# A four-layer graph attention stack: which engine empties PSUM, where set-up and epilogue stand, and how the score row is spread

## Chip, cores and metric

One core of a Trainium2 chip. The metric is the device time of one execution, in microseconds (us). PE is TensorE, DVE is VectorE, ACT is ScalarE, POOL is GpSimd, SP is SyncE, which issues the DMAs.

## The reference

Four layers over the same 4096 nodes, 64 features and a 4096 x 4096 adjacency; each ends with a residual and a layer norm:

```python
Wh = h @ W                                  # layer 2 has no W
e = (Wh @ a1)[:, None] + (Wh @ a2)[None, :]
e = leaky_relu(e, alpha)                    # alpha 0.2, 0.01, 0.01, 0.2
scores = jnp.where(adj > 0, e, -9e15)
h_prime = softmax(scores, axis=1) @ Wh
x = layernorm(x + elu(h_prime))             # layer 2 without elu
```

## The kernel before

A score is leaky_relu(s + d), with s of the row's node and d of the column's. Its exponential is one of two products of a row factor and a column factor, by the sign of s + d. So the kernel never forms the exponentials of 4096 x 4096 scores: it forms two 0/2 matrices in fp8, the positive edges (s + d > 0 and adjacent) and the negative edges, and multiplies each with the values (features times column factor, high and low part in fp16).

**Tiling.** A layer has WG = 4 groups of 1024 rows. A group runs over 16 chunks c; a chunk is CT = 2 tiles of 128 columns. Per chunk:
- `steps` (ACT, L1048; one tile in eight on DVE, L1338): for 1024 rows, is s + d below zero? One instruction per tile, ring of 4 chunks. It reads `srow`, the s of the group's 1024 rows spread over all 128 partitions, scaled by K.
- `edges` (DVE): positive half L1365 (steps xor a constant, and mask), negative half L1370 (steps and mask). A ring of four halves: the positive half of chunk c waits until PE has used that of chunk c-2.
- `products` (PE, L955): 16 matmuls for the positive half, 16 for the negative, into PSUM banks 0 to 2 and 3 to 5.

**A group's epilogue** runs during the next group. `evacuate` (ACT, L1098, ahead of ACT's work after chunk 1) copies the positive sums to SBUF, three instructions, one per bank. `combine_sums` (DVE, L605, after chunk 0) adds the negative sums, eight instructions. PE may start the next group's positive products once a bank is copied, the negative ones once it is combined. Then come quotient (DVE, four instructions), exponential (ACT), residual (DVE), squares (ACT), variance (DVE), a power on POOL (L665) and the normalisation (DVE, L671). The constants `..._AT` say after which chunk each stands; `..._SOON` are for group 0 and group 3.

**Set-up of the next layer** runs in between too: PE transposes a finished group of x (L856), ACT copies (L1111), PE projects (L863), ACT copies the projections (L1020). Group w is set up in group w + 1; the last one, the late set-up, in group 0 of the next layer. The row of the next group is spread by eight transposes of a column (PE, L870, after chunks 1 and 4) and two copies (ACT, L1129, after chunks 3 and 6).

**Layer 0** also loads the adjacency (int32, 64 MB) and turns it into the fp8 mask (DVE, L1208, 128 instructions of 128 x 1024), which stays in SBUF.

Every engine has its own order, written out in the code; they meet through semaphores only.

## Time and profile before

| | |
|---|---|
| median of 3 runs | 736.27 us (736.2 to 736.61) |
| profiled execution | 735.87 us, of which span 734.1 us |
| busy | PE 596.4 (81%), DVE 607.4 (83%), ACT 583.3 (79%), POOL 39.2 (5%) |
| granted TensorE clock, mean | 0.96 of full speed |

The span is from the first instruction to the last; the rest of the time lies around it. Busy times are unions, so overlapping instructions of one engine count once. The adjacency comes in during the first 215 us or so.

### The profile page before, as it was taken

The page shows a single profiled execution, that of the slowest core. Times are in us where ns is not written, and L with a number is a line of the kernel's source. Part 1 is how long each engine was busy: PE and PEld are TensorE (multiplying, and loading weights), DVE is VectorE, ACT ScalarE, POOL GpSimd, SP SyncE. Part 2 cuts the span into 40 slices and gives each one's busy share as a digit, 9 for nine tenths or more (in the row PEclk, how much of TensorE's full clock was granted, in tenths as well). Part 3 has the DMA queues.
Part 4 walks back from the last instruction along what each step waited for, and adds up shares of the span by engine and source line. Part 5 has one row for each costly group of instructions (what it writes and reads, how often), then busy time and mean ns, then how long its engine had stood idle before and what let it go on. Part 6 is the DMA issues. An engine that isn't in the chain of part 4 may idle for free.

```text
span 734.1 us, 20158 instructions
## 1 busy us (share of the span) xinstructions
PE 596.4 (81%) x8696; PEld 554.2 (75%) x8696; DVE 607.4 (83%) x1187; ACT 583.3 (79%) x697; POOL 39.2 (5%) x22
## 2 busy tenths in 40 slices
PE   3577888778786798979796888979897888989890
PEld 2576778667675798979695778979797888979790
DVE  2899999999989788687879788687779778788974
ACT  1787886879779787888888797888888896989960
POOL 0000010020200100000010100000010100000010
PEclk9789999999999999999999999999998999999996
DMA  5999999898740000000000000000000000000000
GB/s 135 411 409 393 325 310 371 317 341 306 260 163 1 2 2 1 3 1 3 1 2 2 2 2 1 3 1 3 1 2 2 2 1 2 17 2 16 2 16 17
DMA packets 27948, 70.68 MB, mean 96 GB/s; under 512 B 11472, under 2 KB 11472, under 8 KB 27856
## 3 DMA queue, kind: packets, MB, share of 16 engines
q1 hardware_dynamic: 27856, 69.37, 26.4%
q8 instruction: 69, 1.13, 0.6%
q14 instruction: 23, 0.19, 0.1%
HBM read 68.31 MB, written 1.05 MB: 94 GB/s over the span
## 4 chain that ended last, share of the span: by engine, by line
DVE 31%; PE 27%; ACT 22%; issue 9%; DMA 4%; POOL 4%; SPq 2%; POOLq 0%; DVEq 0%; ACTq 0%
PE ps L955 22%; ACT steps L1048 18%; DVE edges L1365 7%; DVE mask L1208 7%; DVE edges L1370 6%; DMA stage<-in_adjT_dram 4%; POOL small L665 4%; DVE sums L605 4%; DVE steps L1338 2%; PE ps L1002 1%; PE ps L863 1%; PE ps L969 1%; DVE stage L1284 1%; ACT sums L1098 1%; ACT srow L1129 1%
## 5 line engine op out<-in xcount | busy, mean ns | idle before, releaser
L955 PE MATMUL ps<-vals,edges 128*128 128x130 f16 x8192 | 525.0, 222 | 101.9 <-DVE edges L1365 76.9
L955 PEld LDWEIGHTS ps<-vals,edges 128*128 128x128 fp8e4 x8192 | 489.1, 97 | 137.7 <-DVE edges L1365 73.1
L1048 ACT ACTIVATE steps<-srow,cols 128x1024 fp8e4<-128x1024 f32 x464 | 495.6, 1139 | 0.0
L1365 DVE SCALAR_TENSOR_TENSOR edges<-steps,mask 128x512 uint32<-128x512 uint32 x256 | 176.2, 688 | 46.1 <-PE ps L955 19.9
L1370 DVE TENSOR_TENSOR edges<-steps,mask 128x512 uint32<-128x512 uint32 x256 | 175.8, 687 | 1.8 <-PE ps L955 1.1
L665 POOL TENSOR_TENSOR small<-small,halfneg 128x8 f32<-128x8 f32 x16 | 38.5, 2409 | 685.6 <-DVE small L658 685.6
L1208 DVE TENSOR_SCALAR mask<-mask 128x1024 fp8e4<-128x1024 int32 x82 | 56.4, 690 | 0.6 <-DMA mask<-in_adjT_dram 0.6
L1129 ACT ACTIVATE srow<-ps 128x512 f32<-128x512 f32 x30 | 17.9, 596 | 49.0 <-PE ps L870 48.8
L605 DVE SCALAR_TENSOR_TENSOR sums<-ps,cols,sums 128x130 f32<-128x130 f32 x128 | 34.8, 347 | 14.7 <-ACT sums L1098 14.5
L1338 DVE TENSOR_SCALAR steps<-srow,cols 128x1024 fp8e4<-128x1024 f32 x48 | 35.9, 748 | 0.1
L1208 DVE TENSOR_SCALAR mask<-stage 128x1024 fp8e4<-128x1024 int32 x46 | 31.8, 691 | 3.4 <-DMA stage<-in_adjT_dram 3.2
L1098 ACT COPY sums<-ps 128x390 f32<-128x390 f32 (+1 forms) x48 | 18.1, 448 | 14.2 <-PE ps L955 14.2
L1020 ACT COPY proj<-ps 128x264 f32<-128x264 f32 x32 | 11.0, 381 | 21.4 <-PE ps L863 21.1
L671 DVE SCALAR_TENSOR_TENSOR x<-sums,small 128x512 f32<-128x512 f32 x16 | 11.0, 690 | 15.5 <-POOL small L665 15.5
L1111 ACT COPY shared<-ps 128x512 f32<-128x512 f32 x12 | 7.0, 586 | 18.5 <-PE ps L856 18.5
L870 PE MATMUL ps<-ident,proj 128*128 128x128 f32 x128 | 19.8, 281 | 0.0
L969 PE MATMUL ps<-hsum,tiny 1*128 1x195 f32 (+1 forms) x96 | 18.3, 321 | 0.0
L1284 DVE TENSOR_TENSOR stage<-proj,cols 128x260 f32<-128x260 f32 x48 | 17.6, 425 | 0.6
L1269 DVE SCALAR_TENSOR_TENSOR vals<-vals,stage 128x520 f16<-128x520 f16 x24 | 16.7, 696 | 0.0
L1081 ACT ACTIVATE vals<-stage 128x520 f16<-128x520 f32 x24 | 15.0, 625 | 2.0 <-DVE stage L1284 2.0
L969 PEld LDWEIGHTS ps<-hsum,tiny 1*128 1x128 f32 x96 | 15.2, 183 | 1.8
L856 PE MATMUL ps<-ident,x 128*128 128x128 f32 x64 | 12.0, 318 | 5.3 <-DVE x L671 4.0
(78 smaller groups left out, 247.2 us busy)
## 6 DMA issues: line engine op xcount, KB each, us to landing
mask<-in_adjT_dram SPq DMA_DIRECT2D x82, 512.0 KB, 6.5
stage<-in_adjT_dram SPq DMA_DIRECT2D x46, 512.0 KB, 6.1
x<-in_x_dram SPq DMA_DIRECT2D x4, 256.0 KB, 4.3
out_dram<-x SPq DMA_DIRECT2D x8, 128.0 KB, 2.1
wall<-in_W_dram SPq DMA_DIRECT2D x6, 16.0 KB, 2.0
sums<-in_a_dram SPq DMA_DIRECT2D x4, 0.5 KB, 2.0
sums<-in_WT_dram SPq DMA_DIRECT2D x3, 16.0 KB, 2.0
```

The source lines that it names most:

```text
L605: nc.vector.scalar_tensor_tensor(m.sums[:, b, :], m.ps[:, N_BANK + j, n * 2 * F:(n + 1) * 2 * F], us[:, g * WB + b:g * WB + b + 1], m.sums ...
L665: nc.gpsimd.tensor_tensor(m.deviation, m.square_sum, m.halfneg[:], ALU.pow).then_inc(e.rstd_ready, 1)
L955: last = nc.tensor.matmul(sums, m.edges[:, slot, u, b * P:(b + 1) * P], vals[:, t, part::2, :], start=t == 0 and n == 0, stop=t == NB - 1, ...
L969: nc.tensor.matmul(m.ps[:, P_BANK + j, 0:n * 2 * F].rearrange("p (n f) -> p n f", n=n)[:, :, 0:F], m.tiny[0:1, :].to_broadcast([1, P]), m. ...
L1048: last = nc.scalar.activation(m.steps[:, c % TRING, u, :], m.srow[:, g % 2, :], ACT.Relu, scale=-1.0, bias=d_column(g, last_layer)[:, t:t ...
L1098: nc.scalar.copy(m.sums[:, b:b + n, :].rearrange("p b n -> p (b n)"), m.ps[:, P_BANK + j, 0:n * 2 * F]).then_inc(epi.positive_read, 1)
L1129: nc.scalar.activation(m.srow[:, (g + 1) % 2, half * GN:(half + 1) * GN], m.ps[:, SPREAD_BANK, :], ACT.Copy, scale=K).then_inc(srow_ready, 1)
L1208: nc.vector.tensor_scalar(m.mask[:, g, t, :, :].rearrange("p h n -> p (h n)"), stage_of(n), 0, EDGE, ALU.is_gt, ALU.mult, saturate=False). ...
L1284: last = nc.vector.tensor_tensor(values32(k, first)[:, :, c * F:(c + 1) * F], m.proj[:, t, H_COL:], col[:, t].unsqueeze(2).to_broadcast([P ...
L1338: last = nc.vector.tensor_scalar(m.steps[:, c % TRING, u, :], m.srow[:, g % 2, :], d_column(g, last_layer)[:, t:t + 1], EDGE, ALU.is_lt, A ...
L1365: nc.vector.scalar_tensor_tensor(edges32[:, slot], steps32[:, tslot], EDGE_WORD, mask, ALU.bitwise_xor, ALU.bitwise_and).then_inc(edges_re ...
L1370: nc.vector.tensor_tensor(edges32[:, slot + 1], steps32[:, tslot], mask, ALU.bitwise_and).then_inc(edges_ready, 1)
```

## The change

1. **Evacuation.** In layers 1 to 3 DVE copies the positive sums itself, after chunk 0; only the very last group keeps the ACT copies. The first bank is combined there, the second after the positive edges of chunk 1, the third after its negative edges. The epilogue can now stand between the two halves of a chunk's edges (`finish` at c - 0.5).
2. **Positions.** Quotient, exponential, residual and the rest move by a chunk or two, set-up copies and transposes too; `low_part` of the late values is spread over odd chunks.
3. **Rows.** From the second group of layer 1 on, SP writes the s of a group to DRAM and reads it back to all partitions; PE's transposes and ACT's copies of it go. The row is no longer scaled by K; ACT scales inside its step, DVE has plain columns beside the scaled ones.
4. **Layer 0.** In chunks 2, 5, 8 and 11 the negative edges are not formed. PE multiplies the mask itself (byte 192, which is -2.0 in fp8) and the positive edges with the slope values, whose sign is turned: -(mask - positive) times -(value). That is 32 matmuls in the place of 16, and one DVE instruction less.

```diff
-EDGE_BYTE = 64.0
+EDGE_BYTE = 192.0
+WHOLE = {True: (2, 5, 8, 11), False: ()}
+HALVES = {first: [(c, part) for c in range(NC) for part in range(2) if part == 0 or c not in WHOLE[first]]
+          for first in (True, False)}
...
-EVACUATE_AT, COMBINE_AT = 1, 0
-QUOTIENT_AT, EXP_AT, ELU_AT, SQUARE_AT, VARIANCE_AT, NORM_AT = 1, 4, 4, 7, 7, 8
-QUOTIENT_SOON, EXP_SOON, ELU_SOON, SQUARE_SOON, VARIANCE_SOON, NORM_SOON = 1, 3, 3, 5, 5, 6
-TRANSPOSE_AT, XT_AT, PROJECT_AT, PROJ_AT = 10, 12, 12, 14
-TRANSPOSE_SOON, XT_SOON, PROJECT_SOON, PROJ_SOON = 6, 8, 8, 9
+EVACUATE_AT = 1
+QUOTIENT_AT, EXP_AT, ELU_AT, SQUARE_AT, VARIANCE_AT, NORM_AT = 2, 5, 5, 8, 8, 10
+QUOTIENT_SOON, EXP_SOON, ELU_SOON, SQUARE_SOON, VARIANCE_SOON, NORM_SOON = 1, 3, 2.5, 4, 4, 5
+TRANSPOSE_AT, XT_AT, PROJECT_AT, PROJ_AT = 9, 14, 12, 15
+TRANSPOSE_SOON, XT_SOON, PROJECT_SOON, PROJ_SOON = 4, 7, 6, 9
...
+def evacuate(copy, eng, m, e, k):
+
+    if k >= 1:
+        eng.wait_ge(e.x_ready, k)
     for j, blocks in enumerate(BANK_BLOCKS):
+        eng.wait_ge(e.positive_in_psum, k * 3 + j + 1)
+        b, n = blocks[0], len(blocks)
+        copy(m.sums[:, b:b + n, :].rearrange("p b n -> p (b n)"), m.ps[:, P_BANK + j, 0:n * 2 * F]
+             ).then_inc(e.positive_read, 1)
...
+            for r in range(WG + 1, L * WG):
+
+
+                l, g = (r - 2) // WG, (r - 2) % WG
+                sp.wait_ge(proj_ready, r - WG + 1)
+                sp.dma_start(row_dram[r % 2].rearrange("(b p) -> p b", p=P),
+                             m.proj[:, r % WG * WB:(r % WG + 1) * WB, S_COL],
+                             allow_slow_non_contiguous=True).then_inc(row_out, 16)
+                sp.wait_ge(row_out, 16 * (r - WG))
+                sp.wait_ge(step_act, (r - 1) * NC)
...
+                sp.dma_start(m.srow[:, r % 2, :], row_dram[r % 2:r % 2 + 1, :].to_broadcast([P, WN])
+                             ).then_inc(srow_ready, 16)
...
+                    if whole:
+
+
+                        half, n = b // GB, b % GB
+                        nc.tensor.matmul(sums, m.mask[:, g, t, half, n * P:(n + 1) * P], vals[:, t, part::2, :],
+                                         start=False, stop=False, skip_group_check=True)
...
-                nc.vector.tensor_scalar(m.mask[:, g, t, :, :].rearrange("p h n -> p (h n)"), stage_of(n),
-                                        0, EDGE, ALU.is_gt, ALU.mult, saturate=False).then_inc(masked, 1)
+                nc.vector.tensor_scalar(mask8[:, g, t, :, :].rearrange("p h n -> p (h n)"), stage_of(n),
+                                        0, EDGE_BYTE, ALU.is_gt, ALU.mult).then_inc(masked, 1)
...
+            def finish(l, g, at, first, soon):
+
+
+                k, w = l * WG + g - 1, (g - 1) % WG
+                x = m.x[:, w * WB:(w + 1) * WB, :]
+                if at == 0 and g == 1:
+                    dve.wait_ge(u_ready, l + 1)
+                if first and at == 0:
+                    combine_sums(nc, dve, m, epi, k, w, us, (0, 1, 2))
+                if not first and at == 0:
+                    evacuate(nc.vector.tensor_copy, dve, m, epi, k)
+                    combine_sums(nc, dve, m, epi, k, w, us, (0,))
+                if not first and at in (0.5, 1):
+                    combine_sums(nc, dve, m, epi, k, w, us, (int(at * 2),))
+                if at == (QUOTIENT_SOON if soon else QUOTIENT_AT):
+                    quotient(nc, dve, m, epi, k, x)
```

What the engines do at three places, first of before and then of the change (the changed file has other line numbers).

VectorE at the border of groups 1 and 2 of layer 1 (`sums<-ps,cols,sums` is combine_sums, the four rows with `small` and `pcur` the quotient), before:
```order
L605 SCALAR_TENSOR_TENSOR sums<-ps,cols,sums 128x130 x8
L1338 TENSOR_SCALAR steps<-srow,cols 128x1024
L1365 SCALAR_TENSOR_TENSOR edges<-steps,mask 128x512
L1370 TENSOR_TENSOR edges<-steps,mask 128x512
L615 SCALAR_TENSOR_TENSOR sums<-sums 128x8x65
L618 RECIPROCAL small<-sums 128x8
L621 TENSOR_TENSOR sums<-sums,small 128x8x64
L624 SCALAR_TENSOR_TENSOR sums<-sums,pcur,x 128x8x64
L1365 SCALAR_TENSOR_TENSOR edges<-steps,mask 128x512
L1370 TENSOR_TENSOR edges<-steps,mask 128x512
L1365 SCALAR_TENSOR_TENSOR edges<-steps,mask 128x512
```

The same border in the change:
```order
L606 COPY sums<-ps 128x390 x2
L606 COPY sums<-ps 128x260
L618 SCALAR_TENSOR_TENSOR sums<-ps,cols,sums 128x130 x3
L1396 TENSOR_SCALAR steps<-srow,cols 128x1024
L1428 SCALAR_TENSOR_TENSOR edges<-steps,mask 128x512
L618 SCALAR_TENSOR_TENSOR sums<-ps,cols,sums 128x130 x3
L1439 TENSOR_TENSOR edges<-steps,mask 128x512
L618 SCALAR_TENSOR_TENSOR sums<-ps,cols,sums 128x130 x2
L1428 SCALAR_TENSOR_TENSOR edges<-steps,mask 128x512
L1439 TENSOR_TENSOR edges<-steps,mask 128x512
L628 SCALAR_TENSOR_TENSOR sums<-sums 128x8x65
L631 RECIPROCAL small<-sums 128x8
```

Three copies out of PSUM are new, the eight sums stand in three places, and the quotient has moved behind another pair of edges.

ScalarE at the border of groups 2 and 3 of layer 1 (L1098 the evacuation, L1129 the row copies, L631 the exponential, L652 the squares), before:
```order
L1020 COPY proj<-ps 128x4x66 x2
L1048 ACTIVATE steps<-srow,cols 128x1024 x6
L1098 COPY sums<-ps 128x390 x2
L1098 COPY sums<-ps 128x260
L1048 ACTIVATE steps<-srow,cols 128x1024 x3
L1129 ACTIVATE srow<-ps 128x512
L631 ACTIVATE sums<-sums,pcur 128x8x64
L1048 ACTIVATE steps<-srow,cols 128x1024 x4
L652 ACTIVATE sums<-sums 128x8x64
```

The same border in the change (L1109 are the steps, L644 the exponential, L665 the squares):
```order
L1081 COPY proj<-ps 128x4x66 x2
L1109 ACTIVATE steps<-srow,cols 128x1024 x7
L644 ACTIVATE sums<-sums,pcur 128x8x64
L1109 ACTIVATE steps<-srow,cols 128x1024 x2
L665 ACTIVATE sums<-sums 128x8x64
L1109 ACTIVATE steps<-srow,cols 128x1024 x5
L1170 COPY shared<-ps 128x512
```

Evacuation and row copies are gone; seven steps stand between the copied projections and the exponential.

PE in group 0 of layer 2, with the late set-up (L870 spreads a row, L856 transposes x, L863 projects, L1002 sums features; 32 products are a chunk), before:
```order
L955 MATMUL ps<-vals,edges 128x130 x256
L870 MATMUL ps<-ident,proj 128x128 x4
L955 MATMUL ps<-vals,edges 128x130 x96
L870 MATMUL ps<-ident,proj 128x128 x4
L955 MATMUL ps<-vals,edges 128x130 x64
L856 MATMUL ps<-ident,x 128x128 x4
L955 MATMUL ps<-vals,edges 128x130 x64
L863 MATMUL ps<-wpair,shared 128x132 x4
L955 MATMUL ps<-vals,edges 128x130 x128
```

The same stretch in the change, the 288 products ahead of it left out (that is the last chunks of group 3 and chunks 0 to 4):
```order
L911 MATMUL ps<-ident,x 128x128 x4
L1016 MATMUL ps<-vals,edges 128x130 x64
L918 MATMUL ps<-wpair,shared 128x132 x4
L1016 MATMUL ps<-vals,edges 128x130 x192
L1063 MATMUL ps<-proj,one 128x260 x8
L1016 MATMUL ps<-vals,edges 128x130 x64
```

The spreading is gone, the transposes stand after chunk 4 in the place of 6, the projections after 6 in the place of 8.

## Rows read from the trace of the kernel before

**Rows 1.** Windows: us, busy us and instructions of each engine, granted clock, DMA.
```profile
131.00:178.80 47.80, 38.50 (x538) 34.11 (x539) 46.08 (x82) 37.92 (x43) 3.82 (x1) 0.96 0.93 333
...
276.80:315.50 38.70, 34.58 (x547) 32.80 (x543) 30.22 (x55) 33.33 (x38) 1.64 (x1) 1.00 0.01 2
...
315.50:354.40 38.90, 35.17 (x538) 33.68 (x538) 30.40 (x54) 33.68 (x39) 1.64 (x1) 0.96 0.01 2
...
354.40:396.40 42.00, 35.61 (x550) 33.30 (x551) 36.22 (x73) 36.55 (x47) 2.62 (x1) 1.00 0.01 2
...
396.40:442.80 46.40, 37.60 (x543) 34.69 (x541) 37.51 (x81) 37.17 (x47) 2.62 (x1) 1.00 0.01 2
...
644.80:680.30 35.50, 32.70 (x526) 31.15 (x526) 30.29 (x54) 32.43 (x36) 1.64 (x1) 1.00 0.04 9
```
**Rows 2.** Groups of instructions on the page: busy, mean ns, idle before, releaser.
```profile
L1208 DVE TENSOR_SCALAR mask<-mask 128x1024 fp8e4<-128x1024 int32 x82 | 56.4, 690 | 0.6 <-DMA mask<-in_adjT_dram 0.6
...
L1129 ACT ACTIVATE srow<-ps 128x512 f32<-128x512 f32 x30 | 17.9, 596 | 49.0 <-PE ps L870 48.8
```
**Rows 3.** Waits of 240 to 720 us: total us, times, longest.
```profile
PE ps L955 <- DVE edges L1365: 39.8, 46, 2.5
...
DVE cols L1262 <- ACT proj L1020: 11.4, 3, 3.8
```
**Rows 4.** Timeline of 318 to 345 us: start, us, engine, instructions.
```profile
326.15 0.69 DVE L639 SCALAR_TENSOR_TENSOR sums<-sums 128x512 f32<-128x512 f32 x1
...
328.20 0.75 DVE L1338 TENSOR_SCALAR steps<-srow,cols 128x1024 fp8e4<-128x1024 f32 x1
...
328.86 0.69 DVE L1365 SCALAR_TENSOR_TENSOR edges<-steps,mask 128x512 uint32<-128x512 uint32 x1
...
329.47 0.69 DVE L1370 TENSOR_TENSOR edges<-steps,mask 128x512 uint32<-128x512 uint32 x1
...
329.61 7.54 PE L955 MATMUL ps<-vals,edges 128*128 128x130 f16 x128 [0.93 <-DVE edges L1365]
...
331.81 9.45 ACT L1048 ACTIVATE steps<-srow,cols 128x1024 fp8e4<-128x1024 f32 x9
```
**Rows 5.** The chain that ended last, 240 to 420 us: start, us, what.
```profile
267.00 3.56 PE ps L1002 x16
...
274.24 1.07 PE ps L969 x6
...
303.06 0.44 PE ps L856 x4
...
307.19 0.97 PE ps L863 x8
```
**Rows 6.** DMA issues on the page: count, KB each, median us to landing.
```profile
out_dram<-x SPq DMA_DIRECT2D x8, 128.0 KB, 2.1
```
**Rows 7.** Timeline of 640 to 665 us, a border of layer 3.
```profile
644.92 1.43 PE L955 MATMUL ps<-vals,edges 128*128 128x130 f16 x22 [0.23 <-ACT sums L1098]
...
648.30 2.01 PE L955 MATMUL ps<-vals,edges 128*128 128x130 f16 x32 [0.86 <-DVE edges L1365]
...
648.76 0.70 DVE L615 SCALAR_TENSOR_TENSOR sums<-sums 128x520 f32<-128x520 f32 x1
...
651.12 0.68 DVE L1365 SCALAR_TENSOR_TENSOR edges<-steps,mask 128x512 uint32<-128x512 uint32 x1
...
651.87 5.70 PE L955 MATMUL ps<-vals,edges 128*128 128x130 f16 x96 [1.11 <-DVE edges L1365]
```
**Rows 8.** VectorE's groups by form that read PSUM, 0 to 60 us.
```profile
L1238 DVE COPY vals<-ps 128x256 f32<-128x256 f32 x4 | 1.7, 425 | 3.6 <-PE ps L856 3.6
...
L1249 DVE TENSOR_SCALAR srow<-ps 128x1024 f32<-128x1024 f32 x1 | 1.2, 1225 | 0.2 <-PE ps L870 0.2
```
**Rows 9.** Timeline of 410 to 418 us, late set-up of layer 2.
```profile
413.48 2.62 POOL L665 TENSOR_TENSOR small<-small,halfneg 128x8 f32<-128x8 f32 x1 [41.82 <-DVE small L658]
...
416.87 0.66 PE L856 MATMUL ps<-ident,x 128*128 128x128 f32 x4 [0.73 <-DVE x L671]
```

More of the change, by code:

```diff
@@ L798, in dve_steps, with halves_before, group, made @@
             return here if first else (l - 1) * (WG * made(False, NC)) + (WG * made(True, NC) + here)
+        def halves_before(l, first, ends):
+            def group(first):
+                return len(HALVES[first]) - 2 * ends
+            return 0 if first else WG * group(True) + (l - 1) * (WG * group(False))
+        def made(l, g, c, first):
+            turn = g * NC + c
+            if turn < 0:
+                return halves_before(l, first, 0) + 2 * (turn + 1)
+            here = HALVES[first]
+            return halves_before(l, first, 0) + turn // NC * len(here) + sum(n <= turn % NC for n, _ in here)
+        def slot(g, c, part, first):
+            return (g * len(HALVES[first]) + HALVES[first].index((c, part))) % ERING
         def d_column(g, last_layer):
             return dlast if g == WG - 1 and not last_layer else dneg
+        def d_plain(g, last_layer):
+            return dplainlast if g == WG - 1 and not last_layer else dplain
         def setup(g, first, last_layer):
@@ L1077, in split @@
                 if k < EARLY // VT and not first:
-                    act.wait_ge(edges_used, ((l * WG - 1) * (NC - 1) + 2 * k + 2) * 2)
+                    after = min(sum(c > 2 * k + 1 for c, _ in here) - 2 for here in HALVES.values())
+                    act.wait_ge(edges_used, halves_before(l, False, 1) - after)
                     apart(act, l)
@@ L1182, in _ @@
             layers(layer)
[L1183 removed]
+            evacuate(nc.scalar.copy, act, m, epi, L * WG - 1)
             exponential(nc, act, m, epi, L * WG - 1)
@@ L1410, in layer @@
                             steps(l + 1, 0, 0, False, False)
-                        edges(l, g, c, first, more[1:])
+                        positive_edges(l, g, c, first, more[1:])
+                        if not (first and g == 0):
+                            finish(l, g, c - 0.5, first, soon)
+                        negative_edges(l, g, c, first)
+                        if not (first and g == 0):
+                            finish(l, g, c, first, soon)
                         if g == 0 and first:
```

183 lines of the change are left out of this document (93 added, 90 removed).

## The prediction

> **What bounds the kernel now.** I read the table of windows first, each from one start of the sums (L605) to the next. In layer 0 a group lasts 47.8 us and VectorE is busy for 46.1 of them, PE and ScalarE for 38: VectorE is the bound, and it hardly waits for the adjacency (0.6 us ahead of 82 masks) [rows 1, 2]. In the later layers no engine is full: in 38.9 us PE is busy 35.2, ScalarE 33.7, VectorE 30.4 [rows 1]. The groups of instructions say that ScalarE idled 49.0 us ahead of its row copies L1129, released by PE [rows 2]; the waits of the later layers say that PE idles 39.8 us for positive edges, and VectorE 11.4 us for projections that ScalarE copies [rows 3]. So these layers are a ring of three nearly equal engines, and what counts is who is late at a group's border.
>
> The work without any wait comes from a dense stretch; the distance from start to start I call a pitch [rows 4]. PE: 128 matmuls in 7.54, so a chunk of 32 takes 1.885 us. VectorE: 0.61 between the two halves of the edges (I use 0.60), 0.66 from a step to the next, 2.05 for the residual's four instructions. ScalarE: nine steps in 9.45, 1.05 each. PE's other work is 0.44 for four transposes, 0.97 for projections, 3.56 for the feature sums (group 0), 1.07 for the empty rows [rows 5]. So a group of 16 chunks needs 30.2 + 2.5 = 32.65 us of PE; 28 steps on ScalarE are 29.4, with some 2.3 of other work after the change.
>
> **Layer 0.** Removed: 4 groups x 4 chunks = 16 negative-edge instructions (L1370), 0.60 each by pitch: 9.6 us on the engine that is the bound. Added: 256 matmuls with the mask as weights, 64 per group, 64 x 0.0589 = 3.8 us; PE's busy 38.5 of 47.8 [rows 1] becomes 42.3 of 45.4, so VectorE stays the bound. Their cost is between nothing and 3 us per group, where PE's bursts meet the border. PE's transposes now come after its chunk 9, the normalisation after VectorE's chunk 10, so PE stands until 3.1 us after VectorE finished chunk 9; counted on from there (2.83 us for chunk 11 with its 48 matmuls, 1.885 for the others, 0.97 for projections), PE ends the last chunk just as VectorE gets to the sums: 0 to 1 us in three groups. I take 1 us in all. The plain columns, a few instructions under 0.2 us, cost less than 0.5. The masks stay at 690 ns [rows 2]: same input, same count, a one-byte output as before. **Layer 0: -8.6** (-6 to -9.6).
>
> **Later layers, the row.** 22 copies on ScalarE and 88 transposes on PE go, and above all ScalarE's standing still for PE. The rows come by two DMAs: row r is asked for once the steps of group r-2 are over, nearly a group, some 35 us, before its first use. An output piece of 128 KB lands in 2.1 us [rows 6]; if the 4-byte elements double that and the 512 KB of the other take four times as long, it is 13 us. Cost 0; 22 us more would be needed to be seen.
>
> **Later layers, the sums.** I counted one border through, zero being PE's start on chunk 15 of the old group. Before (layer 3; PE idles 0.23 at 644.92, so chunk 15 began at 642.8): PE begins chunk 1 at 5.5 after 0.86 idle, chunk 2 at 9.05 after 1.11 idle, because the quotient's 2.36 us come between [rows 7]. After: three copies out of PSUM on VectorE. 256 elements took 425 ns and 1024 took 1225 [rows 8], 1.04 ns per element: 390 take 565, 260 take 429; less 0.09 of overlap each, 1.29 together (bounds: 1.0 with each at 425 less overlap, 3.4 with each at 1225). VectorE's first edges of the new group end at 0.65; copies until 1.95; the first bank's sums (0.28 each) until 2.8; a step and positive edges to 4.1; the second bank's sums to 4.9. PE, which could start the second bank of chunk 0's negative products at 3.2, idles 1.8 us. Negative edges and the third bank end at 6.1: 0.85 more. Chunk 1 starts at 6.4, a us later than before. But the quotient now comes after chunk 2: PE idles 0.3 ahead of chunk 3 and 0.65 ahead of chunk 6 (the residual stands after chunk 5). Stalls 3.6, the group 32.65 + 3.6 = 36.3. ScalarE, whose exponential waits until 9.8 and squares until 16.2, is never the late one. In layer 3, without set-up, the same count gives 0.75 us less than before's 35.5 [rows 1].
>
> The Trainium skill (Perfetto Trace Analysis, Optimizing Scalar/DVE Operations) speaks against this move: it puts the fixed part of an access to PSUM at about 125 ns on VectorE and 51 on ScalarE. Estimated from that page the three copies would take 1.46 us, so 2 us more over twelve borders than by the rows; no row here shows a copy of this size on VectorE.
>
> **Later layers, set-up moved.** In groups 3 and 0 (the early and the late set-up) the projections come two chunks sooner on PE, and VectorE's wait for them (11.4 us in three [rows 3]) goes. Against that, PE's transposes stand after chunk 4, the normalisation after VectorE's chunk 5, and POOL's power takes 2.62 us there; PE will wait 2.2 to 2.7 us for it, where it waited 0.73 [rows 9]. The residual inside chunk 3 costs PE another 1.0 to 1.7, the quotient after chunk 1 0.8 to 1.4. Group 3: 32.8 + 6.7 = 39.5 (before 42.0). Group 0: VectorE comes to the border 2.1 us late, from the values of the new layer; PE has done chunks 15 and 0 to 4 and the transposes at 22.8 (11.9 of work, the rest stalls), and 24.4 us follow without a stall (ten chunks, 0.97, 3.56, 1.07): 47.2.
>
> A layer: 36.3 + 36.3 + 39.5 + 47.2 = 159.3 against 38.7 + 38.9 + 42.0 + 46.4 = 166.0 [rows 1], -6.7. Twice that, once -2.2 (the late set-up after layer 0), three times -0.75 in layer 3: **-17.8**. Bounds: 0, where the moved waits eat all, and -40, where every later group runs within 1.5 us of PE's own work.
>
> **Sum.** The profiled execution took 735.87 us, 734.1 of them span; less 8.6 and 17.8 it is 709.5, and the median of the runs is 0.4 above that execution: 710.
>
> **Rivals.**
> 1. *The later layers give next to nothing* (chance 0.18). For it: the border gets to chunk 1 a us later, and VectorE, for whose edges PE waits, gets 1.29 us more per border, 15.5 in all. Against: ScalarE's waits for the row copies cannot come back. Layer 0 and perhaps 3 us are left: 720 to 731, middle 725.
> 2. *The later layers are bound by PE alone* (0.15). For it: engines busy 78 to 90% [rows 1], with the 49 us of ScalarE's idle time cut away. Against: the four halves of the ring hold 3.8 us of PE's work, and a border keeps VectorE away for longer. One to 2 us more off each of twelve groups: 686 to 700, middle 692.
> 3. *Slower: masks at one element per cycle* (0.06). The output of the mask instruction becomes an unsigned byte, with conversion. If that costs the doubled rate, an instruction goes from 690 to about 1225 ns, the row at one element per cycle [rows 8]; 128 x 0.535 = 68 us in the layer where VectorE is the bound: 778. It outweighs the gain from 26/128 = 0.2 us per mask on. Against: input and size are the same, and 690 ns for 1024 elements is already with a conversion to one byte.
> 4. *A late row* (0.02): both step engines wait at chunk 0; beyond 22 us of extra latency each us costs eleven, so it decides from 24 to 25 on.
>
> The Trainium skill (VectorE: DVE Perf Modes, where it tells which mode the hardware takes) makes the doubled rate hang on one source and destination in SBUF, not on the output's type; by it rival 3 falls, and the trace's 690 ns agrees for the one-byte output of before.
>
> **Numbers.** The likeliest case (0.55) lies at 700 to 718; 0.04 is left for 731 to 736. To hold 8 in 10 the range takes in most of rivals 1 and 2: 694 to 728. A change within 0.2% (1.5 us), about what a measurement of this kernel tells from none, gets 0.02, slower 0.08, faster 0.90.
>
> **What would show it.** Masks at 0.69; 240 of the 256 negative-edge instructions left; groups of layer 0 near 45.4 with VectorE over 95% busy; copies out of PSUM on VectorE at 0.56; ScalarE idle behind the exponential, not behind PE's transposes; PE waiting for VectorE's sums some 2.6 us per border, and 2 us for the normalisation in groups 3 and 0; groups of 36.3, 36.3, 39.5, 47.2. The prediction is wrong if the later groups stay at 38.7 or fall below 35, or if PE becomes late in layer 0.

## Result and the profile after

The change runs in 729.54 us (median of 4 runs, 728.67 to 731.9), the kernel before beside it in 736.44 (4 runs): ratio 0.9904, 95% interval 0.9882 to 0.9927. It is 6.9 us faster where I had forecast 26, and 1.5 us above my range. The profiled execution took 731.9 us, 730.0 of them span.

The table of windows, from one start of the sums (after the change, of the copies ahead of them) to the next, as in [rows 1] (us, busy us and instructions of PE, its weight loads, VectorE, ScalarE and POOL, granted clock, DMA share, GB/s). Layer 0 groups 2 and 3 (the window that ends where the next group's sums begin), group 0 of layer 1, groups 1, 2, 3 of layer 1, group 0 of layer 2, a group of layer 3:

```profile
128.21:174.86 46.65, 40.66 (x606) 37.93 (x604) 43.92 (x80) 37.77 (x43) 6.23 (x1) 0.96 0.95 340
174.86:231.28 56.42, 42.56 (x608) 40.25 (x605) 42.66 (x85) 40.98 (x49) 3.22 (x1) 0.91 0.50 160
231.28:277.53 46.25, 38.69 (x526) 36.44 (x527) 40.02 (x87) 36.38 (x44) 3.28 (x1) 0.93 0.06 13
277.53:314.42 36.89, 34.51 (x536) 33.58 (x534) 31.86 (x59) 28.77 (x31) 4.48 (x1) 0.95 0.06 16
314.42:350.64 36.22, 33.10 (x533) 31.82 (x531) 31.50 (x58) 31.62 (x34) 4.48 (x1) 1.00 0.07 17
350.64:394.78 44.14, 37.24 (x552) 35.89 (x549) 36.66 (x76) 35.71 (x42) 3.28 (x1) 0.92 0.06 14
394.78:441.02 46.24, 38.54 (x526) 36.28 (x527) 40.02 (x86) 36.38 (x44) 3.27 (x1) 0.93 0.06 13
641.11:675.53 34.42, 31.48 (x521) 30.40 (x519) 31.36 (x58) 30.53 (x31) 4.49 (x1) 1.00 0.04 10
```

| stretch | before | after | forecast |
|---|---|---|---|
| to the first sums of layer 0 | 83.2 | 81.5 | -2.1 |
| layer 0, the three groups behind them | 146.3 | 149.8 | -6.5 |
| later layers, to the last group's sums | 485.4 | 479.4 | -17.8 |
| rest of the span | 19.2 | 19.3 | 0 |

Two kinds of group miss. Group 3 of layer 0 takes 56.4 us (50.7 before, about 48.5 by the forecast). Group 3 of layers 1 and 2 takes 44.1 and 44.0 (42.0 before, 39.5 forecast). Groups 1 and 2 of those layers are near where they were expected: 36.9, 36.2, 36.4 and 37.6, forecast 36.3. Layer 3, of which 2.25 us were forecast in three groups, gives 0.2.

Groups of instructions on the page, which answer to [rows 2] (busy, mean ns of one, idle before):

```profile
L1439 DVE TENSOR_TENSOR edges<-steps,mask 128x512 uint32<-128x512 uint32 x240 | 164.4, 685 | 16.1 <-PE ps L1016 15.5
L678 POOL TENSOR_TENSOR small<-small,halfneg 128x8 f32<-128x8 f32 x16 | 65.0, 4064 | 654.9 <-DVE small L671 654.9
L1266 DVE TENSOR_SCALAR mask<-mask 128x1024 uint8<-128x1024 int32 x82 | 55.7, 685 | 1.6 <-DMA mask<-in_adjT_dram 1.5
...
L1266 DVE TENSOR_SCALAR mask<-stage 128x1024 uint8<-128x1024 int32 x46 | 31.5, 686 | 8.6 <-DMA stage<-in_adjT_dram 8.5
...
L606 DVE COPY sums<-ps 128x390 f32<-128x390 f32 (+1 forms) x36 | 16.4, 510 | 2.8 <-PE ps L1016 2.8
```

The masks take 685 ns, so rival 3 is out; 240 negative-edge instructions are left; a copy out of PSUM on VectorE takes 510 ns in the mean. The three copies of a border and the sums behind them (start, us, what):

```profile
314.42 1.36 DVE L606 COPY sums<-ps 128x390 f32<-128x390 f32 x3
315.70 0.86 DVE L618 SCALAR_TENSOR_TENSOR sums<-ps,cols,sums 128x130 f32<-128x130 f32 x3
```

From 314.42 to 315.70 is 1.28 us, forecast 1.29; the 1.46 estimated from the Trainium skill (Perfetto Trace Analysis, Optimizing Scalar/DVE Operations) were a little high. New are VectorE's 8.5 us of waiting for adjacency loads (3.2 before, the row below) and POOL's power: 4064 ns each, 2409 in the kernel before.

The masks out of the staging slots, kernel before:

```profile
L1208 DVE TENSOR_SCALAR mask<-stage 128x1024 fp8e4<-128x1024 int32 x46 | 31.8, 691 | 3.4 <-DMA stage<-in_adjT_dram 3.2
```

Waits of 240 to 720 us, for [rows 3] (us in total, times, longest):

```profile
ACT sums L644 <- DVE sums L637: 37.9, 12, 5.9
...
PE ps L1016 <- DVE sums L618: 21.4, 28, 1.6
DVE x L684 <- POOL small L678: 18.3, 12, 1.5
DVE edges L1428 <- PE ps L1016: 18.3, 30, 1.7
...
PE ps L911 <- DVE x L684: 11.7, 8, 3.0
```

PE no longer waits 39.8 us for positive edges (6.5 are left), but 21.4 for the sums at the borders, and 11.7 for the normalisation. Its idle time as a whole is the same: in 240 to 700 us PE is busy 403.3 us before and 403.5 after. ScalarE's waiting moved from the row copies to the exponential: 37.9 us.

The timeline of group 3 of layer 1, the place of the forecast 39.5 (start, us, what; in brackets the idle time before it), to be held against [rows 9]:

```profile
364.79 3.28 POOL L678 TENSOR_TENSOR small<-small,halfneg 128x8 f32<-128x8 f32 x1 [26.39 <-DVE small L671]
...
368.10 0.69 DVE L684 SCALAR_TENSOR_TENSOR x<-sums,small 128x512 f32<-128x512 f32 x1 [1.53 <-POOL small L678]
...
368.85 0.83 PE L911 MATMUL ps<-ident,x 128*128 128x128 f32 x4 [2.95 <-DVE x L684]
...
369.47 5.32 PE L1016 MATMUL ps<-vals,edges 128*128 128x130 f16 x64
...
371.45 0.69 DVE L1428 SCALAR_TENSOR_TENSOR edges<-steps,mask 128x512 uint32<-128x512 uint32 x1 [1.46 <-PE ps L1016]
372.99 0.69 DVE L1439 TENSOR_TENSOR edges<-steps,mask 128x512 uint32<-128x512 uint32 x1 [0.84 <-PE ps L1016]
```

VectorE has nothing to do from 366.57 and POOL's power ends 1.50 us after that, at 368.07, though it began at 364.79. PE stood 2.95 us and then did 64 matmuls in 5.32 us, 83 ns each; at the full clock they take 59 [rows 4]. In 370 to 375 us the granted clock was 0.74. VectorE then waits for PE.

The end of the loads in group 3 of layer 0:

```profile
207.37 0.43 SPq L880 DMA_DIRECT2D row_scratch<-proj  x1
...
210.19 0.69 DVE L1439 TENSOR_TENSOR edges<-steps,mask 128x512 uint32<-128x512 uint32 x1
216.35 0.69 DVE L1266 TENSOR_SCALAR mask<-stage 128x1024 uint8<-128x1024 int32 x1 [5.48 <-DMA stage<-in_adjT_dram]
```

SP sends the row's first write right behind the last adjacency load. VectorE then stands 5.48 us for a load, while the DMA engines move 43 GB/s in 210 to 215 us, and nothing from 214 to 216. PE stands 4.69 us behind it.

### The profile page after: what moved, and what is told of

Its sections match the earlier page's. It is cut to its first block, busy times and chain, and to the rows that moved or that the text cites. A ratio compares the mean times of both kernels' runs of the same rounds, so it can differ in the third digit from the quotient of the medians.

```text
span 730.0 us, 20497 instructions
## 1 busy us (share of the span) xinstructions
PE 597.9 (82%) x8864; PEld 567.6 (78%) x8864; DVE 614.9 (84%) x1217; ACT 560.0 (77%) x640; POOL 65.7 (9%) x22
## 4 chain that ended last, share of the span: by engine, by line
DVE 35%; PE 28%; ACT 11%; issue 9%; POOL 7%; DMA 5%; SPq 2%; DVEq 0%; POOLq 0%; ACTq 0%
PE ps L1016 23%; ACT steps L1109 10%; POOL small L678 7%; DVE edges L1428 7%; DVE edges L1439 7%; DVE mask L1266 5%; DVE sums L618 4%; DMA mask<-in_adjT_dram 3%; DMA stage<-in_adjT_dram 2%; DVE steps L1396 2%; PE ps L1063 1%; DVE small L655 1%; DVE stage L1342 1%; DVE vals L1327 1%; DVE sums L652 1%
## 5 line engine op out<-in xcount | busy, mean ns | idle before, releaser
L1016 PE MATMUL ps<-vals,edges 128*128 128x130 f16 x8192 | 536.0, 223 | 80.4 <-DVE edges L1428 33.8
L1016 PEld LDWEIGHTS ps<-vals,edges 128*128 128x128 fp8e4 x8192 | 505.9, 98 | 102.7 <-issue 33.1
L1109 ACT ACTIVATE steps<-srow,cols 128x1024 fp8e4<-128x1024 f32 x464 | 493.2, 1138 | 10.5 <-DVE edges L1439 10.5
L1439 DVE TENSOR_TENSOR edges<-steps,mask 128x512 uint32<-128x512 uint32 x240 | 164.4, 685 | 16.1 <-PE ps L1016 15.5
L678 POOL TENSOR_TENSOR small<-small,halfneg 128x8 f32<-128x8 f32 x16 | 65.0, 4064 | 654.9 <-DVE small L671 654.9
L1266 DVE TENSOR_SCALAR mask<-mask 128x1024 uint8<-128x1024 int32 x82 | 55.7, 685 | 1.6 <-DMA mask<-in_adjT_dram 1.5
L644 ACT ACTIVATE sums<-sums,pcur 128x512 f32<-128x512 f32 x16 | 11.7, 731 | 43.9 <-DVE sums L637 43.8
L1266 DVE TENSOR_SCALAR mask<-stage 128x1024 uint8<-128x1024 int32 x46 | 31.5, 686 | 8.6 <-DMA stage<-in_adjT_dram 8.5
L1013 PE MATMUL ps<-vals,mask 128*128 128x130 f16 x256 | 32.5, 223 | 0.0
L684 DVE SCALAR_TENSOR_TENSOR x<-sums,small 128x512 f32<-128x512 f32 x16 | 11.1, 692 | 24.7 <-POOL small L678 24.7
L1013 PEld LDWEIGHTS ps<-vals,mask 128*128 128x128 fp8e4 x256 | 25.2, 98 | 0.0
L665 ACT ACTIVATE sums<-sums 128x512 f32<-128x512 f32 x16 | 10.2, 640 | 16.1 <-DVE sums L659 16.1
L606 DVE COPY sums<-ps 128x390 f32<-128x390 f32 (+1 forms) x36 | 16.4, 510 | 2.8 <-PE ps L1016 2.8
```

Of the source, the lines that this page charges most:

```text
L678: nc.gpsimd.tensor_tensor(m.deviation, m.square_sum, m.halfneg[:], ALU.pow).then_inc(e.rstd_ready, 1)
L1013: nc.tensor.matmul(sums, m.mask[:, g, t, half, n * P:(n + 1) * P], vals[:, t, part::2, :], start=False, stop=False, skip_group_check=True)
L1016: last = nc.tensor.matmul(sums, lhs, vals[:, t, part::2, :], start=t == 0 and b % 3 == 0, stop=t == NB - 1, skip_group_check=True)
L1109: last = nc.scalar.activation(m.steps[:, c % TRING, u, :], m.srow[:, g % 2, :], ACT.Relu, scale=-K, bias=d_column(g, last_layer)[:, t:t + ...
L1266: nc.vector.tensor_scalar(mask8[:, g, t, :, :].rearrange("p h n -> p (h n)"), stage_of(n), 0, EDGE_BYTE, ALU.is_gt, ALU.mult).then_inc(mas ...
L1439: nc.vector.tensor_tensor(edges32[:, slot(g, c, 1, first)], steps32[:, tslot], mask, ALU.bitwise_and).then_inc(edges_ready, 1)
```

## Experiments

My theory after the traces: separate losses at three places (the row write, PE standing at the early transposes with a lower clock behind it, POOL held up by VectorE). Rival: part 4, or the evacuation on VectorE, costs what is missing. Medians are given beside the kernel before in the same set (736.0 to 736.9); ratios with 95% intervals.

**The first row after the masks.**

```diff
+            sp.wait_ge(masked, WG * NB)
             for r in range(WG + 1, L * WG):
```

> The change, with one wait more: SP sends the first row of layer 1 to DRAM only when the last mask is made. Theory (the 1024 four-byte pieces of the first row get in the way of the last adjacency loads, which were issued just ahead of them and took 9 us to land): VectorE's wait of 5.5 us for the last load in group 3 of layer 0 goes, that group takes about 51.5 in the place of 56.4 us, and the whole is 4 to 5.5 us shorter, near 725. Rival (the loads themselves are late, because the masks free the staging slots late or the DMA engines are full): the wait stays over 4 us, and the whole is within 1 us of the change's 729.5.

Measured 727.21 us (725.88 to 729.45), ratio 0.9870 (0.9850 to 0.9891). VectorE's waits at the end of the loads, and SP's row write:

```profile
207.86 0.69 DVE L1267 TENSOR_SCALAR mask<-stage 128x1024 uint8<-128x1024 int32 x1 [1.89 <-DMA stage<-in_adjT_dram]
...
210.31 0.69 DVE L1267 TENSOR_SCALAR mask<-stage 128x1024 uint8<-128x1024 int32 x1
...
211.03 0.38 SPq L881 DMA_DIRECT2D row_scratch<-proj  x1
```

Groups 2 and 3 of layer 0:

```profile
127.94:173.40 45.46, 39.46 (x612) 36.74 (x610) 43.73 (x79) 38.16 (x44) 6.24 (x1) 1.00 0.96 349
173.40:223.76 50.36, 42.28 (x601) 40.29 (x598) 42.47 (x86) 40.21 (x47) 3.22 (x1) 0.90 0.57 184
```

The last mask no longer waits, the longest wait near the end is 1.89 us in the place of 5.48, and the group takes 50.4: the write was in the way of the loads. (The row's read is no rival: in the change it is issued at 223.26, after the wait.) How so small a write holds a load back is not shown. Only 2.3 us of the 6 arrive at the end. Later groups 0 took 47.2 us in the place of 46.2 at a granted clock of 0.89 (0.93 in the change): part of it goes back there. Group 2 of layer 0, with the same code in both, took 45.5 here at clock 1.00 and 46.65 in the change at 0.96.

**PE's transposes one chunk later.**

```diff
-TRANSPOSE_SOON, XT_SOON, PROJECT_SOON, PROJ_SOON = 4, 7, 6, 9
+TRANSPOSE_SOON, XT_SOON, PROJECT_SOON, PROJ_SOON = 5, 7, 7, 9
```

> The change, with PE's transposes of the early and late set-up behind its chunk 5 in the place of 4, and the projections behind 7 in the place of 6. Theory (PE runs into transposes whose x is not there, stands 3 us, and is then given the lower clock for 5 us): PE's idle time ahead of the transposes in group 3 falls from 2.95 to about 1 us, the 64 matmuls behind them come at 59 ns each in the place of 83, and the four groups 3 and 0 of layers 1 and 2, with group 3 of layer 0, get 1.5 to 2.5 us shorter each: 720 to 724. Rival (VectorE is the late one there anyway, and PE's standing only moves): PE's wait is found again ahead of the edges, and the whole is within 1.5 us of 729.5.

Measured 725.54 us (724.09 to 726.75), ratio 0.9859 (0.9840 to 0.9878). Transposes and the matmuls behind them in group 3 of layer 1, and that group's window:

```profile
365.64 0.66 PE L911 MATMUL ps<-ident,x 128*128 128x128 f32 x4 [0.81 <-DVE x L684]
...
366.25 3.85 PE L1016 MATMUL ps<-vals,edges 128*128 128x130 f16 x64
```

```profile
347.44:388.25 40.81, 34.73 (x552) 32.91 (x549) 36.21 (x76) 34.17 (x40) 3.28 (x1) 1.00 0.06 15
```

PE's wait is 0.81, the 64 matmuls take 3.85 us (60 ns each), and the group 40.8 at clock 1.00. PE's busy time fell from 37.2 to 34.7 us with the same 552 matmuls. The whole gains 4.0 us and not 5.5 to 9.5: the three groups 3 are 3.1 to 3.3 us shorter each, the groups 0 are not (46.5 for 46.2).

**Part 4 undone.**

```diff
-WHOLE = {True: (2, 5, 8, 11), False: ()}
+WHOLE = {True: (), False: ()}
```

> The change without its part 4: in layer 0 too every chunk has its negative edges. Theory (part 4 gives VectorE about 0.6 us per edge saved, of which VectorE's longer waits for POOL's power hide a part): groups 1 and 2 of layer 0 go from 46.7 back to 47.8 to 49.1, the whole is 4 to 8 us longer, 733 to 738. Rival (PE's 256 extra matmuls cost as much as VectorE saves, since PE then comes late to the border and to the transposes): the whole is within 2 us of 729.5, or faster.

Measured 735.63 us (10 runs), ratio 0.9989 (0.9972 to 1.0007). Groups 1 to 3 of layer 0:

```profile
83.27:130.99 47.72, 38.31 (x544) 35.80 (x542) 45.91 (x84) 37.41 (x42) 6.17 (x1) 0.93 0.94 339
130.99:178.85 47.86, 38.65 (x547) 36.14 (x545) 46.14 (x84) 38.23 (x44) 6.24 (x1) 0.93 0.93 335
178.85:235.49 56.64, 41.04 (x539) 38.59 (x536) 45.01 (x89) 39.68 (x47) 3.82 (x1) 0.85 0.50 160
```

So part 4 is worth 6.1 us, and parts 1 to 3 together nothing that can be measured. Group 3 takes 56.6 us without part 4 as well, so part 4 is not what made it long; nor did it make it shorter. The profiled execution is the slowest of the ten, 8.2 us of span over the change's: 4.2 of them lie in layer 0 (1.8, 1.0, 1.2 and 0.2 us), the rest mainly in two later groups 0 (48.5 us for 46.2) whose code is the same.

**Normalisation straight behind the variance.**

```diff
-QUOTIENT_AT, EXP_AT, ELU_AT, SQUARE_AT, VARIANCE_AT, NORM_AT = 2, 5, 5, 8, 8, 10
-QUOTIENT_SOON, EXP_SOON, ELU_SOON, SQUARE_SOON, VARIANCE_SOON, NORM_SOON = 1, 3, 2.5, 4, 4, 5
+QUOTIENT_AT, EXP_AT, ELU_AT, SQUARE_AT, VARIANCE_AT, NORM_AT = 2, 5, 5, 8, 8, 8
+QUOTIENT_SOON, EXP_SOON, ELU_SOON, SQUARE_SOON, VARIANCE_SOON, NORM_SOON = 1, 3, 2.5, 4, 4, 4
```

> The change, with the normalisation straight behind the variance (after chunk 8, and after chunk 4 where the epilogue is early), so that VectorE stands still while POOL takes the power. Theory (POOL's power does not get its operands while VectorE works; its 3.3 to 6.2 us are VectorE's next instructions and then 1.5 us of its own): every power takes 1.64 us, VectorE waits 1.6 to 1.9 us for it, hardly more than the 1.53 it waits now, x is ready 1.5 to 4 us sooner, PE's wait ahead of the early transposes falls from 2.95 to about 1.3 us, and the whole is 3 to 8 us shorter, 722 to 727. Rival (the power takes its 3.3 to 6.2 us whatever VectorE does): VectorE waits 3.3 us or more each time, and the whole is 10 us or more longer than 729.5.

Measured 722.86 us (721.02 to 725.39), ratio 0.9809 (0.9783 to 0.9835). POOL's power in all 16 groups (count: shortest/median/longest ns), and the windows of group 3 of layer 1 and group 0 of layer 2:

```profile
L678 POOL TENSOR_TENSOR small<-small,halfneg x16: 1635/1637/1651, 106.6 to 713.0; 128x8 f32<-128x8 f32 x16
```

```profile
345.10:386.78 41.68, 36.04 (x552) 34.52 (x549) 36.49 (x76) 35.60 (x42) 1.64 (x1) 0.96 0.06 14
386.78:431.76 44.98, 38.18 (x526) 35.57 (x527) 39.97 (x87) 36.37 (x44) 1.64 (x1) 0.92 0.05 14
```

Every power takes 1.64 us once VectorE stands still for it. VectorE waits 28.1 us in all 16, where it waited 24.7 in the change: the work that was put into the gap had only held POOL up. x is ready sooner, and PE's wait for it (240 to 720 us) falls from 11.7 to 5.7 us; the whole gains 6.7.

**The three together.** The three diffs above in one kernel.

> The change with all three edits of the first set: first row after the masks, early transposes behind chunk 5 and projections behind 7, normalisation straight behind the variance. Theory (three separate losses: the row in the way of the loads, PE standing at early transposes, POOL kept from its operands): they add but for the share that two of them remove at the same place (PE's wait), so 716 to 720; PE waits under 0.3 us ahead of every transpose; group 3 of layer 0 near 49, of layers 1 and 2 near 40. Rival (all three only ease the same place, and VectorE's own work is the bound there): not under 721.

Measured 731.78 us (730.29 to 732.69), ratio 0.9938 (0.9915 to 0.9960): slower than each of the three alone. The theory is refuted, and the rival's reason was another. Two instructions of PE and ScalarE in group 0 of layer 2, and the group's window:

```profile
406.58 3.65 PE L1017 MATMUL ps<-vals,edges 128*128 128x130 f16 x32 [2.82 <-DVE edges L1429]
...
411.11 0.59 ACT L1171 COPY shared<-ps 128x512 f32<-128x512 f32 x1 [4.92 <-PE ps L912]
```

```profile
386.86:436.81 49.95, 41.03 (x526) 38.35 (x527) 40.08 (x86) 37.87 (x46) 1.64 (x1) 0.86 0.05 12
```

ScalarE's copy of the transposed x stands after its chunk 7. With the transposes behind PE's chunk 5, and PE late by a wait of 2.82 us and a stretch at 114 ns per matmul (32 in 3.65 us), ScalarE stood 4.92 us there, with the steps of the next chunks queued behind that copy. The group took 49.95 us, 45.0 in the run before. VectorE's times up to there are the same in both runs within 0.1 us. In the run before, the transposes stand in the gap and divide it into stands of 1.56 and 0.61 us, and the 64 matmuls behind them take 61 ns each; here PE stands 2.82 us at a stretch, and its granted clock is 0.50 from 406.6 to 411.0.

**Two of the three.** First row after the masks, normalisation at once; the transposes stay behind chunk 4.

> The first row after the masks and the normalisation straight behind the variance; PE's transposes stay behind chunk 4, projections behind 6. Theory (the three edits together were 9 us slower than the best of them because, with the transposes behind chunk 5, ScalarE stood 4.9 us ahead of its copy of them, which stands after its chunk 7, and the steps behind that copy were late; with the transposes behind chunk 4 x is there in time for both): groups 0 of layers 1 and 2 at 45 to 46.5 in the place of 49 to 50, and the whole 718 to 722. Rival (first row and normalisation hinder each other in some other way): 726 or more.

Measured 718.67 us (717.55 to 719.57), ratio 0.9757 (0.9745 to 0.9770). Groups 0 of layers 2 and 3 take 45.0 us. The one constant row that separates this kernel from the one before it is worth 13 us.

**ScalarE evacuates again in the later layers.** Once on the change, once on the kernel just told of.

```diff
-                        if first and g >= 1 and c == EVACUATE_AT:
-                            evacuate(nc.scalar.copy, act, m, epi, g - 1)
+                        if not (first and g == 0) and c == EVACUATE_AT:
+                            evacuate(nc.scalar.copy, act, m, epi, l * WG + g - 1)
...
-                    evacuate(nc.vector.tensor_copy, dve, m, epi, k)
```

> The change, but ScalarE copies the positive sums in the later layers too (after its chunk 1, as in the kernel before); the sums stay split in three places, rows by DMA, positions as in the change. Theory (the copies on VectorE cost 1.29 us per border on the engine that PE waits for there, and ScalarE has idle time of 38 us ahead of the exponential): groups 1 and 2 of layers 1 and 2 stay within 0.5 us of the 36.3 to 37.6 of the change, and what was gained against 38.7 there comes from the row copies that left ScalarE; the whole is 726 to 732. Rival (the move of the evacuation is what gained 2 us per group): groups 1 and 2 go back to 38 or more and the whole is over 737.

> The run before, and ScalarE copies the positive sums in the later layers too. Theory (the evacuation on VectorE is a loss of about 5 us, since VectorE is what PE waits for at the border and in the late set-up): 3 to 7 us under the run before, 713 to 718. Rival (the gain of ScalarE's evacuation was another guise of the later x, which the normalisation has cured already): within 1.5 us of the run before.

Measured 723.75 us (720.5 to 731.04), ratio 0.9810 (0.9774 to 0.9845), on the change, and **713.4 us** (711.59 to 716.16), ratio 0.9698 (0.9679 to 0.9718), on the other, in the same set as that one's 718.67. Group 1 of layer 1, group 3 of layer 1, group 0 of layer 2 of the second:

```profile
267.27:303.55 36.28, 32.96 (x537) 31.94 (x535) 30.50 (x56) 32.30 (x36) 1.64 (x1) 1.00 0.06 16
340.17:380.57 40.40, 33.94 (x544) 32.43 (x542) 35.22 (x71) 35.70 (x44) 1.64 (x1) 1.00 0.06 15
380.57:425.22 44.65, 37.89 (x538) 35.39 (x536) 38.71 (x83) 35.93 (x46) 1.64 (x1) 0.96 0.06 13
```

Both times 5 to 6 us faster; the first spreads over 10 us, and its profiled execution is the slowest of the four, with one wait of VectorE of 3.96 us at a border for which the profile names no engine. Groups 1 and 2 do not go back to 38.7: the evacuation on VectorE was no part of the gain there, it was a loss.

**ScalarE takes two banks of three**, on the three edits together: `evacuate` gets a list of banks, VectorE copies the first, ScalarE the other two after its chunk 2.

> The three edits together, and in the later layers VectorE copies only the first bank of positive sums, ScalarE the second and third, after its chunk 2. Theory (VectorE is what PE waits for at the border, ScalarE has time there): VectorE saves 0.9 us per border, PE's waits for the sums fall from some 21 us to about 14, and the whole is 3 to 8 us shorter than with the three edits alone. Rival (ScalarE then comes late with its copies or with the steps behind them): no gain, or up to 5 us longer, with PE or VectorE waiting for ScalarE's copies.

Measured 726.08 us (723.48 to 727.15), ratio 0.9849 (0.9819 to 0.9880), 5.7 us under the 731.78 of its base in the same set. PE's waits for VectorE's sums (240 to 720 us) are 10.0 us in the place of 20.6, and group 0 of layer 2 took 48.4 us in the place of 49.95.

**PE kept busy in its wait**, with 24 and then with 12 matmuls.

```diff
+                if w >= WG - 2:
+                    for n in range(24):
+                        nc.tensor.matmul(m.ps[:, SETUP_BANK, 0:P], m.ident[:], m.ident[:],
+                                         start=True, stop=True, skip_group_check=True)
                 pe.wait_ge(epi.x_ready, j + 1)
```

> The change, with 24 matmuls of the identity by itself (2.6 us at the full clock) ahead of PE's wait for the normalisation, in the early and late set-ups only; their result is overwritten. Theory (the lower granted clock behind the transposes of group 3 comes from PE's standing there): the matmuls behind the transposes of group 3 in layers 1 and 2 come at 59 ns in the place of 83, and those groups are 1 to 2 us shorter: 724 to 728. Rival (the lower clock comes for another reason, or costs nothing, since VectorE is the late one): the clock falls there all the same, or the groups keep 44.1; 729 to 733.

Measured 736.81 us (10 runs), ratio 1.0002 (0.9982 to 1.0022): the 24 took 5.4 us and made the transposes late.

> As the run with 24 matmuls in PE's wait, with 12: those 24 took 5.4 us in the place of the 2.6 that I had worked out (each is two passes), overran the wait of 2.95 us and made every set-up 2.5 us late, though the matmuls behind the transposes then came at 60 ns and not at 83. Twelve take 2.7 us and fit. Theory (the lower clock behind the transposes comes from PE's standing): 60 ns per matmul there, group 3 of layers 1 and 2 at 42 to 43 us in the place of 44.1, the whole 1 to 4 us under the change's 729.5. Rival (the clock costs nothing): within 1 us of 729.5 though the clock stays up.

Measured 730.64 us (727.82 to 733.25), ratio 0.9922 (0.9901 to 0.9943). Group 3 of layer 1, then its window and that of group 1:

```profile
369.75 2.89 PE L973 MATMUL ps<-ident 128*128 128x128 f32 x24
...
372.86 0.66 PE L911 MATMUL ps<-ident,x 128*128 128x128 f32 x4 [0.22 <-DVE x L684]
...
373.35 3.85 PE L1020 MATMUL ps<-vals,edges 128*128 128x130 f16 x64
```

```profile
354.65:397.19 42.54, 38.41 (x576) 37.10 (x573) 36.68 (x76) 35.61 (x42) 3.28 (x1) 0.96 0.06 14
279.13:318.36 39.23, 35.70 (x537) 34.70 (x535) 32.06 (x60) 28.77 (x31) 4.48 (x1) 0.91 0.05 15
```

The clock stays up behind the filled wait (64 matmuls in 3.85 us) and the group is 1.6 us shorter, 42.5 for 44.1, with the same x at the same place. So the stand does bring the lower clock, and it costs 1.6 us. The theory holds for the clock and for this group, but not for the whole. In this execution the clock fell in group 1 of layer 1 (0.91, 39.2 us for 36.9), and the whole gains nothing. It fell behind a longer stand: VectorE waits 1.27 us ahead of the second bank's sums, for something in which the profile names no engine (`remote`), so that PE stands 2.98 us ahead of its second bank, 1.62 in the change:

```profile
283.99 0.88 DVE L618 SCALAR_TENSOR_TENSOR sums<-ps,cols,sums 128x130 f32<-128x130 f32 x3 [1.27 <-remote]
```

What VectorE waited for there is open.

**Rows by PE and ScalarE again.** The spreading transposes and row copies of the kernel before in all layers, no row DMA; then the same with the order of PE's work after chunk 4 turned round (the diff).

```diff
+                        if c in SPREAD_AT and not (g == WG - 1 and last_layer):
+                            spread_next(l, g, SPREAD_AT.index(c), last_layer)
                         if setup(g, first, last_layer):
...
-                        if c in SPREAD_AT and not (g == WG - 1 and last_layer):
-                            spread_next(l, g, SPREAD_AT.index(c), last_layer)
```

> The change, with the rows of the later layers spread by PE's transposes and copied by ScalarE, as in the kernel before (and no row DMA anywhere). Theory (what the change gains in the later layers is ScalarE's time: 22 copies of 0.6 us and the standing for PE ahead of them): 8 to 15 us slower in the later layers, less about 3 us in layer 0 where no row write disturbs the last loads: 734 to 742, groups 1 and 2 at 38 or more. Rival (ScalarE only trades its wait for the transposes against the wait for the exponential, and the rows gave nothing): 725 to 731, groups 1 and 2 at 36 to 37.

> As the run with the rows spread by PE, but PE's four spreading transposes after chunk 4 stand ahead of the four transposes of x, not behind them. In that run ScalarE stood 91.7 us for the row copies (36.2 in the kernel before), up to 9.2 at a time: the row's transposes had got behind PE's wait for the normalisation. Theory (most of the 20 us that the rows by PE cost on top of the change is this order, and the rows by DMA are worth the rest): groups 3 and 0 of the later layers fall from 46 to 47 and 51 us to about 44.5 and 48, groups 1 and 2 stay, ScalarE's wait for the row's transposes is under 50 us, and the whole is 736 to 743. Rival (ScalarE stands because PE itself is late, whatever the order): within 3 us of 749.9.

Measured 749.94 us (749.43 to 752.51), ratio 1.0192 (1.0176 to 1.0208), and 730.82 us (729.97 to 733.59), ratio 0.9934 (0.9917 to 0.9950). ScalarE's wait for the row's transposes, 240 to 700 us, first of the first, then of the second:

```profile
ACT srow L1172 <- PE ps L911: 91.7, 15, 9.2
```

```profile
ACT srow L1172 <- PE ps L911: 66.7, 15, 9.2
```

Group 3 of layer 0 and group 1 of layer 1 of the second:

```profile
174.00:222.89 48.89, 40.17 (x608) 37.96 (x605) 42.50 (x85) 41.00 (x49) 3.22 (x1) 0.97 0.52 173
269.36:306.48 37.12, 33.84 (x544) 32.80 (x542) 32.14 (x59) 29.49 (x33) 2.08 (x1) 1.00 0.01 2
```

The first run had put the row's transposes behind PE's wait for x and priced that order, at 19 us. With the order right, the rows by PE are only 1.3 us slower than the change as a whole, which two sets can hardly tell from nothing; the forecast of 736 to 743, with a wait of ScalarE under 50 us, missed on both counts. The later layers, from 222.9 us on, take 486.5 us where the change takes 479.4, so the rows by DMA gain 7 us there, in groups 1 and 2 (37.1, 37.0, 38.7 and 38.4 us for 36.9, 36.2, 36.4 and 37.6) and in layer 3; group 3 of layer 0 takes 48.9 where the change takes 56.4, so the first one loses 7.5 (the order plays no part in that: the other run has 49.4 there).

**The fastest kernel with the same order in layer 0.**

> The fastest run so far (first row after the masks, normalisation straight behind the variance, ScalarE evacuates), with the same order in layer 0: the row's transposes ahead of those of x. Theory (ScalarE stood 4.9 us for the row copy in group 3 of layer 0, behind PE's wait for x): that group goes from 49.0 to 47 to 48 us and the whole from 713.4 to 711 to 713. Rival (VectorE and the loads set the end of that group): no change, within 1 us of 713.4.

Measured 714.17 us (710.48 to 715.45), ratio 0.9691 (0.9670 to 0.9712): no change. ScalarE waits 3.2 us less for the row in that group and 2.3 us more for VectorE's columns.

## Why the prediction was wrong

The direction was right, the size was not. By its own steps:

- **Layer 0, -8.6.** Measured by itself part 4 gives 6.1 us, just within the range given for it (6 to 9.6). The groups' 45.4 us is right where the clock holds (45.2 to 45.7 in seven of the experiments), and 46.7 in the change, at clock 0.96. In group 3 the forecast took off the same 2.15 us; there part 4 gave 0.2.
- **The row, cost 0.** This step failed. I had worked out 22 us of slack for the row's own use, and not asked what its write, 1024 elements of 4 bytes, does to the last adjacency loads. I had also read VectorE's wait for the adjacency at 82 of the 128 masks alone (0.6 us); at the other 46, made from `stage`, it waited 3.2 us already in the kernel before. It costs group 3 of layer 0 6 us (the first experiment) to 7.5 (the run without row DMAs).
- **Set-up moved: group 3 at 32.8 + 6.7 = 39.5.** This step failed, and twice. PE's idle time came out near it: 44.14 - 37.24 = 6.9 us, though 6.7 adds up the lower ends of the waits I had given. PE's 32.8 us of work were taken at the full clock; the profile has it busy 37.2, and 34.7 in the run in which the clock holds, so 2.5 us are the lower clock behind PE's stand. The other 1.9 are there at clock 1.00 too; part of them may be the way busy time is counted (the group was busy 35.6 before), and no run separates that. At clock 1.00 the group takes 40.8. And POOL's 2.62 us came from a row of the kernel before, with two instructions of VectorE behind the variance; with a step more, they became 3.28, in layer 0 up to 6.2, and PE's wait 2.95. Twice 4.6 us of the 11.8 that the later layers lack.
- **Group 0, 47.2.** Measured 46.2; PE waited 1.96 us for the normalisation there, forecast 2.2 to 2.7. The group 0 of layer 1 gained 1.1 us of 2.2, and layer 3 0.2 of 2.25; no run follows these up.
- **The sums at the border, 36.3.** Right in size (36.8 in the mean of four). Copies of 0.51 us; PE's waits for the sums of 21.4 us in eleven borders, 1.9 each (forecast 2.6). But the evacuation on VectorE, which the term is about, has no part in the gain: with ScalarE evacuating, these groups take 35.9 to 36.6, and the last 37.5 and 37.9. VectorE's copies cost 5.3 us over the kernel. Of the 2.0 us per group against the kernel before, the rows by DMA give 1.0 (the run with the rows by PE: 37.8 in the mean). The rest falls by subtraction to the positions and to the sums in three places; no run undid these.
- **Against rival 1: "ScalarE's waits for the row copies cannot come back".** They came back in large part, at another place. ScalarE was idle 66.1 of 460 us before (busy 393.85) and 80.2 after (busy 379.76), 33.4 of it ahead of the exponential. What the rows by DMA are worth in the later layers is 7 us, and the first one takes as much away in layer 0. The result lies at the upper end of rival 1's 720 to 731, and its reason, VectorE's 1.29 us more per border, is one of the three that the runs show; it counted 15.5 us for it, the runs 5.3.
- **Rivals 2, 3 and 4** are out: groups of 36 us and more, masks at 685 ns, no step engine waiting long for a row.

With the first row held back, the normalisation at once and ScalarE evacuating, which is no longer the change as forecast, the kernel runs in 713.4 us, 3.0% under the kernel before. That is 16 of the missing 19.5 us; the last 3.5 I can't assign. Alone the three edits give 2.3, 6.7 and 5.8 us, 14.8 together, so these three nearly add up. The transposes one chunk later do not: 4.0 us gained alone, 13 lost beside the first two.

## What to carry to other kernels

When a transfer is made cheap for the one who waits for it, ask what else is in the DMA queues when it is issued: here the write of the first row cost in one group as much as all eleven rows gave. Work put between a VectorE instruction and the POOL instruction that depends on it may hold POOL up; try the two side by side. And a position on one engine is priced only together with the positions that it meets on the others: one chunk on PE gained 4 us in one kernel and lost 13 in another, and 19 us of an experiment was the order of four transposes.
